# Score masks as a TensorE product ahead of the blocks; denominators in two partition bands

**Profiler page.** The page is one execution under the profiler, slowest core; times in us unless marked ns, Lnnn a source line. Parts: engine busy times, 40 slices in busy tenths (PEclk is TensorE's granted clock), DMA queues, the critical chain, the costliest instruction groups (busy, mean ns, idle before and its releaser), DMA issues.

```text
span 1404.3 us, 39287 instructions
## 1 busy us (share of the span) xinstructions
PE 1207.7 (86%) x14456; PEld 1103.8 (79%) x14457; DVE 906.5 (65%) x2400; ACT 427.9 (30%) x733; POOL 587.1 (42%) x694
## 2 busy tenths in 40 slices
PE   5998998989889989898895539999999999999920
PEld 3876977878869878787693539999999999999920
DVE  5998988889889888897887434333333333333336
ACT  3453433423424334234331122222222222222200
POOL 3442555552645555536543040041450431506545
PEclk9999999999989999999996659999999999999965
DMA  4310030120300301202003221212122121214338
GB/s 171 121 51 2 2 100 31 49 82 2 99 31 2 99 31 52 79 2 84 32 3 120 98 75 35 70 68 99 37 99 80 56 99 37 99 37 129 96 108 254
DMA packets 70206, 99.11 MB, mean 71 GB/s; under 512 B 6544, under 2 KB 62496, under 8 KB 68816
## 3 DMA queue, kind: packets, MB, share of 16 engines
q1 hardware_dynamic: 51472, 58.25, 12.8%
q0 software_dynamic: 8256, 29.76, 6.3%
q10 hardware_dynamic: 10368, 9.44, 1.9%
HBM read 60.55 MB, written 36.88 MB: 69 GB/s over the span
## 4 chain that ended last, share of the span: by engine, by line
PE 62%; DVE 22%; POOL 7%; issue 6%; ACT 1%; DMA 1%; POOLq 0%; DVEq 0%; SPq 0%; ACTq 0%
PE pM L1127 11%; PE pA L1114 10%; PE pS L1114 10%; PE pA L910 6%; PE pA L893 5%; DVE AT L1247 5%; PE pM L1013 5%; PE pY L977 4%; PE pY L1138 3%; PE pS L915 2%; DVE den L1272 2%; PE pM L1003 2%; DVE YN_l L1287 1%; POOL kP L498 1%; PE pM L1004 1%
## 5 line engine op out<-in xcount | busy, mean ns | idle before, releaser
L675 ACT ACTIVATE work<-pA 128x512 f32<-128x512 f32 x224 | 131.3, 595 | 231.3 <-PE pA L893 164.9
L1586 DVE TENSOR_TENSOR YT<-pS,YT 128x704 f32<-128x704 f32 x72 | 64.2, 891 | 199.6 <-ACT YT L835 199.6
L893 PE MATMUL pA<-hT_h,big 128*128 128x512 f32 x512 | 173.7, 410 | 3.4 <-ACT work L675 1.6
L1127 PE MATMUL pM<-big,hT_h 128*128 x864 | 160.6, 286 | 5.9 <-issue 3.9
L1114 PE MATMUL pA<-big,hC_h 128*128 x576 | 146.4, 336 | 1.1 <-DVE hC_l L1573 1.1
L1127 PEld LDWEIGHTS pM<-big,hT_h 128*128 128x128 f32 x864 | 135.1, 189 | 11.5 <-issue 9.5
L1114 PE MATMUL pS<-big,hC_h 128*128 x576 | 139.6, 324 | 0.0
L1247 DVE STREAM_TRANSPOSE AT<-sm 32x256 f32<-32x256 f32 x256 | 111.2, 434 | 25.3 <-PE pY L977 19.0
L1127 PE MATMUL pM<-big,hT_l 128*128 x432 | 121.7, 282 | 0.0
L893 PEld LDWEIGHTS pA<-hT_h,big 128*128 128x128 f32 x512 | 98.8, 193 | 29.0 <-issue 2.7
L835 ACT ACTIVATE YT<-pA 128x704 f32<-128x704 f32 x72 | 54.7, 760 | 212.6 <-PE pS L1114 212.6
(11 more groups left out here) (213 smaller groups left out, 3085.4 us busy)
## 6 DMA issues: line engine op xcount, KB each, us to landing
expert_rows<-zrow SPq DMA_DIRECT2D x8, 1152.0 KB, 6.7
YT<-dispatched_rows SPq DMA_DIRECT2D x72, 128.0 KB, 2.1
expert_rows<-YT ACTq DMA_DIRECT2D x72, 128.0 KB, 1.7
work<-w POOLq DMA_DIRECT2D x6, 1408.0 KB, 7.2
x_sb<-x SPq DMA_DIRECT2D x8, 512.0 KB, 7.3
xr<-x SPq DMA_DIRECT2D x8, 512.0 KB, 4.9
rows<-mod_rows SPq DMA_DIRECT2D x8, 512.0 KB, 5.6
x_after_attention<-x SPq DMA_DIRECT2D x8, 512.0 KB, 3.1
```

Of the source, the lines that this page charges most:

```text
L675: nc.scalar.activation(dst, src, ACT.Copy).then_inc(s_pe, 1)
L893: last = mm(pA[:, (KD + 7 * g + i) % 2, :], still, moving, start=(k == 0 and m == 0), stop=(k == KD - 1 and m == 2))
L1127: last = mm(pXY[:, 1, 0:D], still, moving, start=(c == 0 and m == 0), stop=(c == FC - 1 and m == 2))
L1586: v.tensor_tensor(hh[:, :, :], p13[1][:, :, 0:FF // 2], gg[:, :, :], ALU.mult).then_inc(s_mu, 1)
```

**Old kernel.**

- time, median of 3: 1403.31 us (1402.9 to 1407.46)
- the profiled execution, its span: 1406.08 us, 1404.3 us
- TensorE busy: 1207.7 us, 86%
- VectorE busy: 906.5 us, 65%
- GpSimd busy: 587.1 us, 42%
- ScalarE busy: 427.9 us, 30%
- chain that ended last: TensorE 62%, VectorE 22%, GpSimd 7%, issue 6%
- mean granted clock of TensorE: 0.929

**Reference program.**

```python
S = jnp.einsum('bnid,bnjd->bnij', ql, kl)          # blocks of 16 x 16
if lvl == 0:
    S = jnp.where(jnp.triu(jnp.ones((BLOCK, BLOCK), bool), 1), neg_max, S)
S = S - S.max(-1, keepdims=True)
A = jnp.exp(S)
y = jnp.einsum('bnij,bnjd->bnid', A, vl)
Av = A.sum(-1)
...
Ysum = Ysum + jnp.where(keep[None, :, None], y, 0.0)
Asum = Asum + jnp.where(keep[None, :], Av, 0.0)
...
out = Ysum / (Asum + EPS)[..., None]
```

**Patch.** The masks and the identity are copied once into the tensor big (ident_r, masks_r, of type float32r). For each e, a product identity x mask (repeated along the columns) starts the bank, and the score blocks are added to it. VectorE takes the maximum and subtracts it reading pS itself; the scale moves into ScalarE's exp, which for the pooled levels becomes two instructions of 64 columns. The release of pS to TensorE is now the subtraction, where it was the masking pass. The denominators lie as two bands of 16 partitions (0 and 32) by 256 columns in place of 16 x 512, with their low parts at partitions 64 and 96 of the same tensor, so that one product with a selection matrix of four bands broadcasts both.

```diff
@@ -130,7 +130,8 @@
         wout_sb = sb("wout_sb", [P, 8, D])
         bias_row = wout_sb[:, 0:1, :]
 
-        den_h, den_l = (big[:, 2 * WQ + i * SEQ:2 * WQ + (i + 1) * SEQ] for i in range(2))
+        den_hl = big[:, 2 * WQ:2 * WQ + SEQ]
+        ident_r, masks_r = big[:, 2 * WQ + SEQ:2 * WQ + SEQ + P], big[:, 2 * WQ + SEQ + P:2 * WQ + SEQ + P + 96]
         wout_h, wout_l = (big[:, 2 * WQ + 2 * SEQ + i * 8 * D:2 * WQ + 2 * SEQ + (i + 1) * 8 * D]
                           .rearrange("p (c n) -> p c n", c=8) for i in range(2))
         rout_sb = sb("rout_sb", [P, KD, EXPERTS])
@@ -161,7 +162,7 @@
         MG = sb("MG", [P, 2, 2, P + 64])
         YT = sb("YT", [P, 8, SEQ])
         YN_h, YN_l = (sb("YN_" + n, [P, 8, SEQ // 2], F32R) for n in "hl")
-        den = sb("den", [HEADS, SEQ])
+        den = sb("den", [32 + HEADS, D])
         rows = sb("rows", [P, 4, D])
         xr = sb("xr", [P, TT, D])
         x2 = sb("x2", [P, TT, D])
...
...
@@ -691,8 +693,11 @@
             def exps(step, level, e):
 
                 act.wait_ge(s_sb_[level], 2 * step + e + 1)
-                piece = PIECES[level]
-                nc.scalar.activation(sm[:, e, piece], sm[:, e, piece], ACT.Exp).then_inc(s_ex[level], 1)
+                lo = PIECES[level].start
+                for at, n, scale in (((lo, 2 * TT * 32, DH ** -0.5),),
+                                     ((lo, 64, DH ** -0.5 / 4), (lo + 64, 64, cst[:, C_SC2:C_SC2 + 1])))[level]:
+                    nc.scalar.activation(sm[:, e, at:at + n], sm[:, e, at:at + n], ACT.Exp,
+                                         scale=scale).then_inc(s_ex[level], 1)
 
             def results(b, g):
 
@@ -716,8 +721,10 @@
 
                 act.wait_ge(s_rd, b + 1)
                 if isinstance(b, int) and b == 0:
-                    act.wait_ge(s_wol, 2)
-                copy(den_h[0:HEADS, :], den[:, :], s_dh)
+                    act.wait_ge(s_wol, 1)
+                for band in range(2):
+                    rows_ = slice(band * 32, band * 32 + HEADS)
+                    copy(den_hl[rows_, band * D:(band + 1) * D], pM[rows_, 0, 0:D], s_dh)
 
             act.wait_ge(s_mod, 2)
             evac_x(0)
@@ -913,7 +920,7 @@
 
             def block(e, u, c, quad, q, k):
                 return mm(pS[quad * 32:(quad + 1) * 32, e, (2 * u + c) * 32:(2 * u + c + 1) * 32],
-                          q, k, start=True, stop=True)
+                          q, k, start=False, stop=True, skip_group_check=True)
 
             def scores(b, g):
 
@@ -921,12 +928,15 @@
                 if isinstance(step, int) and step == 0:
                     pe.wait_ge(s_mod, NMOD)
                 pe.wait_ge(s_pe, job(b, g, 3) + 1)
-                if some(4 * step):
-                    needed = held(pe, 4 * step)
-                    pe.wait_ge(s_mk[1], 1)
-                    pe.wait_ge(s_mk[1], needed)
+                if some(2 * step):
+                    pe.wait_ge(s_sb_[1], 2 * step)
+                else:
+                    pe.wait_ge(s_mk, 2)
                 for e in range(2):
                     lo, hi = e * DH, (e + 1) * DH
+                    mm(pS[:, e, PIECES[0]].rearrange("p (n r) -> p n r", r=32), ident_r,
+                       masks_r[:, 0:32].unsqueeze(1).broadcast_to([P, 2 * TT, 32]),
+                       start=True, stop=False, skip_group_check=True)
                     for u in range(TT):
                         for c in range(2):
                             for quad in range(4):
@@ -937,12 +947,15 @@
             def pooled_scores(b, g):
 
                 step = b * GROUPS + g
-                pe.wait_ge(s_mk[0], 2 * step + 2)
+                pe.wait_ge(s_sb_[0], 2 * step + 2)
                 needed = held(pe, 12 * step + 12)
                 pe.wait_ge(s_qk, 1)
                 pe.wait_ge(s_qk, needed)
                 for e in range(2):
                     lo, hi = e * DH, (e + 1) * DH
+                    mm(pS[:, e, PIECES[1]].rearrange("p (m n r) -> p m n r", m=2, r=32), ident_r,
+                       masks_r[:, 32:96].rearrange("p (m r) -> p m r", m=2).unsqueeze(2).broadcast_to([P, 2, 2, 32]),
+                       start=True, stop=False, skip_group_check=True)
                     for c in range(2):
                         for u in (4, 5):
                             for quad in range(4):
@@ -986,22 +999,26 @@
                 if some(b):
                     pe.wait_ge(s_pb, b)
                 pe.wait_ge(s_ba, 5 * b + 1)
-                for u in range(UNITS):
-                    last = nc.tensor.transpose(pM[0:HEADS, u // 4, (u % 4) * P:(u % 4 + 1) * P],
-                                               rs_done[:, u, :], ident)
+                for band in range(2):
+                    rows_ = slice(band * 32, band * 32 + HEADS)
+                    for i in range(2):
+                        mm(pM[rows_, 0, i * P:(i + 1) * P], rs_done[:, 2 * band + i, :], ident, start=True, stop=True)
+                    pieces = ((TT, 64 * band, 64, 0), (TT + 1, 32 * band, 32, 64), (TT + 1, 64 + 16 * band, 16, 96))
+                    for u, at, n, to in pieces + (((TT + 1, 96, 16, 112),) if band else ()):
+                        last = mm(pM[rows_, 1, to:to + n], rs_done[:, u, :], ident[:, at:at + n],
+                                  start=True, stop=True)
                 last.then_inc(s_rt, 1)
 
             def broadcast_sums(b):
                 pe.wait_ge(s_rd, b + 1)
-                pe.wait_ge(s_dl, b + 1)
+                pe.wait_ge(s_dl, 2 * b + 2)
                 if isinstance(b, int) and b == 0:
                     pe.wait_ge(s_late, 48)
                     pe.wait_ge(s_woh, 2)
-                    pe.wait_ge(s_wol, 3)
+                    pe.wait_ge(s_wol, 2)
                 for c in range(8):
                     pe.wait_ge(s_yn, 8 * b + c + 7)
-                    mm(pM[:, c % 2, :], sel_p[:, c, :], den_h, start=True, stop=False)
-                    mm(pM[:, c % 2, :], sel_p[:, c, :], den_l, start=False, stop=True).then_inc(s_bc, 1)
+                    mm(pM[:, c % 2, :], sel_p[:, c, :], den_hl, start=True, stop=True).then_inc(s_bc, 1)
 
             def projection(b, half):
 
@@ -1193,7 +1210,10 @@
             stats1(0)
             normalise1(0)
             dve.wait_ge(s_cst, 48)
+            v.tensor_copy(ident_r, ident).then_inc(s_mk, 1)
+            v.tensor_copy(masks_r, cst[:, C_M0:C_M0 + 96]).then_inc(s_mk, 1)
             v.tensor_copy(base[:, TT, :], cst[:, C_CAP:C_CAP + 8]).then_inc(s_ba, 1)
+            v.memset(pM[0:32 + HEADS, :, 0:D], 0.0)
             v.memset(mx[:, :, :], 0.0).then_inc(s_yn, 8)
 
             dve.wait_ge(s_silu, 1)
@@ -1210,24 +1230,14 @@
             def exponents(b, g, level):
 
                 step = b * GROUPS + g
-                pieces = (((0, 2 * TT, DH ** -0.5, C_M0),),
-                          ((2 * TT, 2, DH ** -0.5 / 4, C_M1), (2 * TT + 2, 2, cst[:, C_SC2:C_SC2 + 1], C_M2)))[level]
                 cols = slice(0, 2 * TT) if level == 0 else slice(2 * TT, 2 * UNITS)
                 for e in range(2):
                     dve.wait_ge(s_sc[level], 2 * step + e + 1)
-                    for lo, n, scale, mask in pieces:
-                        piece = slice(lo * 32, (lo + n) * 32)
-                        v.scalar_tensor_tensor(
-                            sm[:, e, piece].rearrange("p (n r) -> p n r", r=32),
-                            pS[:, e, piece].rearrange("p (n r) -> p n r", r=32), scale,
-                            cst[:, mask:mask + 32].unsqueeze(1).broadcast_to([P, n, 32]),
-                            ALU.mult, ALU.add).then_inc(s_mk[level], 1)
-                    dve.wait_ge(s_mk[level], (level + 1) * (2 * step + e + 1))
-                    tiles = sm[:, e, PIECES[level]].rearrange("p (n r) -> p n r", r=32)
-                    v.tensor_reduce(mx[:, e, cols], tiles, AX.X, ALU.max).then_inc(s_mx[level], 1)
+                    tiles, raw = (buf[:, e, PIECES[level]].rearrange("p (n r) -> p n r", r=32) for buf in (sm, pS))
+                    v.tensor_reduce(mx[:, e, cols], raw, AX.X, ALU.max).then_inc(s_mx[level], 1)
                     dve.wait_ge(s_mx[level], 2 * step + e + 1)
                     n = tiles.shape[1]
-                    v.tensor_tensor(tiles, tiles, mx[:, e, cols].unsqueeze(2).broadcast_to([P, n, 32]),
+                    v.tensor_tensor(tiles, raw, mx[:, e, cols].unsqueeze(2).broadcast_to([P, n, 32]),
                                     ALU.subtract).then_inc(s_sb_[level], 1)
 
             def weights(b, g, level):
@@ -1235,7 +1245,7 @@
                 step = b * GROUPS + g
                 units = slice(0, TT) if level == 0 else slice(TT, UNITS)
                 for e in range(2):
-                    dve.wait_ge(s_ex[level], 2 * step + e + 1)
+                    dve.wait_ge(s_ex[level], (level + 1) * (2 * step + e + 1))
                     tiles = sm[:, e, PIECES[level]].rearrange("p (u c r) -> p u c r", c=2, r=32)
```

(36 more changed lines are left out.)

**Predicted.** In attention neither TensorE nor VectorE has much slack, so both counts matter. TensorE's own work about 15 us less and its idle time 18 to 25 us less give about 34 us less: 1370 us, between 1350 and 1390.

**After the run.** Run time stayed within half a per cent, up by 0.28%.

The changed kernel takes 1406.82 us (median of 11 runs, 1404.78 to 1408.63); the kernel before, on the same chip, takes 1402.18 us (11 runs). The ratio is 1.0028, 95% interval 1.0017 to 1.0040: slower by 0.3%, where 1370 us was forecast. The profiled execution spans 1405.1 us. The work did move as planned.

A forecast was written before the change was run, and what follows sets the result against it.

The forecast's parts named there:

- TensorE's own work falls by about 15 us: Attention part: one of two broadcast products per head pair goes, mask products are added; TensorE's own work falls about 15 us.
- 36 us less for the broadcasts: TensorE loses one of two broadcast products per pair of heads, 36 us busy, though division keeps part of that.
- The mask products, 18 us: TensorE gains 64 mask products of 256 columns and 64 of 128, about 18 us at 0.19 us per 256 columns.
- TensorE's idle time, "a third to a half", 18 to 25 us less: TensorE's idle time in eight attention batches, 54 us, falls by a third to a half through shorter denominators and lighter VectorE.
- VectorE 75 to 80 us less: VectorE in attention: masking pass 57 us, reciprocal 13, operations beside it 3, subtraction 8 or so; together 75 to 80 less.
- The denominators and the handover: Reciprocal halves to 256 columns, 13 us over eight batches; score bank's handover isn't later, maximum and subtraction replacing mask and maximum.
- The rival: TensorE is the bound: mask products cost 37 us, transposes 11, shorter broadcasts return nothing; about 1415 us, slower given 0.06.
- the shorter broadcasts return nothing: The rival's claim for TensorE's broadcast products in attention: shortening them gains nothing, since the division behind them paces them.

**Why the prediction was wrong.**

Forecast was 1370 us (1350 to 1390) and slower with a chance of 0.06; measured was 1406.82 us, 0.3% slower than before.

- **Main cause of the outcome.** VectorE's loop over batches 2 to 6 came to lie over three blocks of 256 instructions instead of two. At each of its four jumps back VectorE stops for 5.0 to 5.3 us and again for 1.1 to 1.3 us. The changed kernel with 36 idle memsets ahead of its first work, which shift that loop and do nothing else, has no stop and takes 1381.5 us, 25.3 us less. The kernel before with 209 such memsets has the stops and takes 1426.0 us, 23.6 us more; with 130 it has none and takes 1403.4 us. The forecast had no term for this at all. It took the differences in the operations for the whole change.
- **How the stops reach the time.** At each, TensorE idled for 3.3 to 3.7 us in two or three pieces, and its granted clock then stood at 0.50 for some 6 us. A batch took 95.7 us, 89.3 us with the loop moved: of the 6.4 us between them 3.3 are idle time of TensorE (5.2 us for 1.9) and 3.1 are busy time (90.5 us for 87.4).
- **"TensorE's own work falls by about 15 us."** This step failed, with the stops or without. In the kernel with the loop moved TensorE's busy time is 1225.2 us for 1207.7, 17.5 us more. The forecast's own terms, 36 us less for the broadcasts and 18 us more for the masks, give 18 and not 15. Measured over the three batches, with overlapping products counted once: the broadcasts went from 7.5 to 3.8 us in a batch, 29 us over eight and not 36; the score blocks with their mask products from 8.3 to 13.3 us, 39 us more and not 18; the transposes of the row sums from 0.8 to 1.4 us, 5 us more, where the sum had nothing.
- **The mask products, 18 us.** Mis-sized as work of TensorE: the price was taken from products of 256 columns in a row of equal ones, 0.19 us of busy time each. Between blocks of 64 x 32 they take 0.33 us each, and on TensorE's timeline each group of scores is 1.1 us longer, 36 us over 32 groups. In the kernel's time they cost 18.5 us (the kernel without them takes 1363.1 us), near the forecast's 18, but by luck: at double the price, half is hidden by waits that come back when they go.
- **TensorE's idle time, "a third to a half", 18 to 25 us less.** Too small for the change itself. With the loop moved it falls from 7.8 to 1.9 us in a batch, some 47 us over eight. From 100 to 900 us the waits ahead of the broadcasts fell by 21 us, ahead of the pooled scores (for GpSimd's queries) by 11 us, ahead of the projection by 6 us. The second of these stood in no term, and it stays at 12.7 us where the masks are left on VectorE. In the changed kernel as it is, idle time falls to 5.2 us, the forecast's third, but only because the stops give part of it back.
- **VectorE 75 to 80 us less.** Right in kind, low in size: 11.4 us in each batch, 89 us in all. The forecast's own terms (57, 13, 3 and 8 us) add up to 81. Reciprocal 1753 ns for 3341, subtraction 425 ns for 538.
- **The denominators and the handover.** The denominators' part alone brought 16 us, to 1386.4 us; the wait ahead of the broadcasts fell from 36.0 to 14.4 us. That the score bank isn't handed over later was right: with the loop moved no wait of TensorE for VectorE's subtraction is seen from 100 to 850 us, and the 3.9 us that it waits for it in the changed kernel stand at the stops.
- **The rival.** It had the kernel slower through the mask products (37 us) and the transposes (11 us). The first is near the 36 us measured on TensorE's timeline, the second measured 5 us, and "the shorter broadcasts return nothing" did not come true. Its terms make 48 us, so 1415 us follows only if 36 us are set against them; it names part of VectorE's gain for that and works out no figure. The masks and bands without the stops make the kernel 1.6% faster, so this is not why it was slower.

Had the loop not moved, the change would have brought 21 us of the forecast 34, a time inside the range. The direction would have been right, the size in part by luck: TensorE's work came out some 33 us above the forecast and its idle time some 25 us below it, and the two errors cancel in the main. No run takes the transposes or the bands' broadcast apart, so how the missing 13 us divide stays open.

**What to carry to other kernels.**

When a change adds or removes instructions, look in the trace after at the first instruction of each loop body: idle time there with no releaser, beside more packets in an instruction queue, is a cost of place and not of the work. A few idle instructions ahead of the loop, where the engine waits anyway, tell in one run what the change itself is worth. A small product between products of another tile shape is to be priced from a row of that mixture, not from a stream of equal ones. What a move from one engine to another is worth is the difference of two terms, and each wants its own run: 9 us less of VectorE in each batch brought 23 us (1386.4 us with the masks on VectorE and the denominators changed, 1363.1 us with no mask on any engine), although VectorE was not the busiest engine, and the products that replaced its work on TensorE took 18.5 us of them back.

**What the runs showed of the hardware that was not expected.**

- A loop of 297 instructions on VectorE cost 6.3 us for each jump back at one place and nothing 36 instructions further on. The places that cost lie as if blocks were 256 instructions long: the second, shorter stop stood at about instruction 448 in two kernels and at about 704 in a third.
- The loss is passed on in full although VectorE had about 19 us of slack in a batch (69.8 us busy of 89.3), because it ends in a wait of TensorE and a stretch at half its clock: after 3.5 us of waits the granted clock was 0.50 from 484 to 490 us, and a run of 24 products of 512 columns that began in it and ended at 493.5 us took 7.9 us, 5.8 us at full clock.
- 209 memsets of one column on VectorE, set into its waits, did not delay the work behind them: 61 of them ran in 1.75 us, 29 ns each, and with 130 of them the kernel takes 1403.4 us for 1402.9.
- GpSimd is busy 44.8 us in a batch for 48.4 before, by no edit of its own; with the denominators' part alone, the masking pass still on VectorE, it is 46.4. No run isolated why.
- The rows of the profile by form count overlapping products twice where forms are interleaved: the transposes of the row sums add up to 21 us by form for 6.5 before, but to 1.44 us in a batch for 0.82 when the overlaps count once.
